# A fused transformer block with routed experts: last logits stored by two queues, first search step split, rows and last gathers in smaller pieces

## The diff under test

- The last 8 pairs' third store of logits goes by ScalarE's queue; SyncE keeps the other two, and each part is read back on its own semaphore.
- VectorE makes masks, constants and step sizes for the search between two parts of the last pair's work, not after it.
- The first search step is split: masks, signs and counts of the first 1152 (masks) and 1024 (signs) of 1408 columns come before the late logits are there, the rest after.
- Threshold to all partitions: one instruction for two.
- Comparing, prefixes, ranks and first ranks go by 2 experts, not 4. The lookup signals each half of 4 chunks; for expert 0 rows are found by halves, and gathers wait by halves.
- Rows of 3 experts, not 5, are found ahead of the expert stage.
- In the expert stage the order of turning, up, down and lookup changes; the last expert's gathers go by quarters, one among the adds of each of the last four experts; its last half is worked on in two pieces of 2 chunks.

```diff
-LOOK = 5
+LOOK = 3
...
+        PIECES = 2 * E + 1
+
+        def piece(n):
+
+            if n < 2 * E - 1:
+                return n // 2, range(4 * (n % 2), 4 * (n % 2) + 4)
+            at = 4 + 2 * (n - 2 * E + 1)
+            return E - 1, range(at, at + 2)
...
-                sp.dma_start(rest_dram[part].rearrange("e p t -> p e t"), lg[:, :, 2, pairs]
-                             ).then_inc(b_ls, 16)
+                if part == 0:
+                    sp.dma_start(rest_dram[part].rearrange("e p t -> p e t"), lg[:, :, 2, pairs]
+                                 ).then_inc(b_rs, 16)
 
             def by_group(part):
 
-                sp.wait_ge(b_ls, 48 * (part + 1))
+                sp.wait_ge(b_ls, 32 * (part + 1))
                 a, b, c = sum(PARTS[0:2 * part]), sum(PARTS[0:2 * part + 1]), sum(PARTS[0:2 * part + 2])
                 there_now = b_ll if part else b_le
                 sp.dma_start(lgs[:, a:b], ab_dram[part].rearrange("e p c t -> e (p c t)").rearrange(
                     "e (k n) -> (e k) n", k=GRP)).then_inc(there_now, 16)
+                sp.wait_ge(b_rs, 16 * (part + 1))
...
+            pe.matmul(B[4][:, 0:3 * E], ones_b[:], halves_b[:], start=True, stop=False)
+            count_columns(0, 1, range(EARLY_BLOCKS))
+            count_columns(1, 2, range(EARLY_BLOCKS))
+            count_signs(1)
+            count_columns(2, 3, range(BY_ACT // 128, BLOCKS))
+            count_columns(0, 4, range(EARLY_BLOCKS, BLOCKS))
+            count_columns(1, 5, range(EARLY_BLOCKS, BLOCKS)).then_inc(b_fo, 1)
+            sum_of_columns(1)
+            with pe.Fori(2, HI_STEPS + 1) as i:
...
-            def prefixes(g):
-
+            def prefixes(k):
+
+                g, m = k // 2, k % 2
                 if g:
                     pe.wait_ge(b_ch, 2)
                 for w, ready in enumerate((b_eq, b_gt)):
-                    for e in range(g * HE, (g + 1) * HE):
+                    for e in range(2 * k, 2 * k + 2):
...
-                last.then_inc(b_lo, 1)
+                    if c % 4 == 3:
+                        last.then_inc(b_lo, 1)
 
             prefixes(0)
             ranks_before_columns(0)
+            prefixes(1)
             prefix_changes(0)
             lookup(0)
+            ranks_before_columns(1)
             prefix_changes(1)
-            prefixes(1)
-            ranks_before_columns(1)
+            prefixes(2)
+            ranks_before_columns(2)
             lookup(1)
+            prefixes(3)
             prefix_changes(2)
+            ranks_before_columns(3)
             prefix_changes(3)
             for e in range(2, LOOK):
                 lookup(e)
...
+            for n in range(2 * E - 1):
+                e = n // 2
+                expert_up(n)
+                if n % 2 == 0:
+                    if n >= 2:
+                        expert_down(n - 1)
+                    if e + LOOK < E:
+                        lookup(e + LOOK)
+                elif e + 1 < E - 1:
+                    turn_gathered(e + 1)
                     expert_down(n - 1)
-                expert_up(n)
-                if ahead is not None:
-                    turn_gathered(ahead, (0, 1) if ahead < E - 1 else (0,))
-                if 1 <= n < 2 * E - 1:
+                    val_logits(e + 1)
+                else:
                     expert_down(n - 1)
-                if ahead is not None and ahead < E - 1:
-                    val_logits(ahead)
-                if n % 2 == 1 and n // 2 + LOOK < E:
-                    lookup(n // 2 + LOOK)
+                    turn_gathered(E - 1, (0,))
+            turn_quarter(0)
+            val_logits_of_pieces(range(0, 6), 2 * E)
+            expert_down(2 * E - 2)
+            expert_up(2 * E - 1)
             expert_down(2 * E - 1)
+            turn_quarter(1)
+            val_logits_of_pieces(range(6, 8), 2 * E + 1)
+            expert_up(2 * E)
+            expert_down(2 * E)
...
+                if t == PAIRS:
+                    act.wait_ge(s_lg, PAIRS)
+                    act.dma_start(rest_dram[1].rearrange("e p t -> p e t"), lg[:, :, 2, EARLY:PAIRS]
+                                  ).then_inc(b_rs, 16)
...
+                act.wait_ge((b_le, b_ll)[k], 32)
+                part = (slice(0, EARLY_N), slice(EARLY_N, GN))[k]
+                act.activation(prs[:, part], lgs[:, part], ACT.Exp, bias=ngown[:]).then_inc(b_ps, 1)
+
+            act.wait_ge(b_no, 1)
+            exp_part(0)
             act.wait_ge(b_in, 1)
-            act.wait_ge(b_hl, 2)
+            act.wait_ge(b_hl, 1)
             count(hi)
+            exp_part(1)
             with act.Fori(1, HI_STEPS) as i:
...
                     maxima(t)
+                    masks_and_weights()
                     invert(t)
                     keep_rest_T(t)
+                    lifts_of_steps()
                     residual(t, par)
                     stats_h1(t, par)
 
...
+            EARLY_PART, LATE_PART = slice(0, EARLY_BLOCKS * 128), slice(EARLY_BLOCKS * 128, GN)
+            dve.wait_ge(b_ps, 1)
+            dve.tensor_copy(hi[:, 0:EARLY_N], halves[:, 1, 0:EARLY_N]).then_inc(b_hl, 1)
+            dve.wait_ge(b_hl, 1)
+            count(hi, ((0, EARLY_PART), (1, EARLY_PART)))
+            dve.wait_ge(b_ps, 2)
+            dve.tensor_copy(hi[:, EARLY_N:GN], halves[:, 1, EARLY_N:GN]).then_inc(b_hl, 1)
             dve.wait_ge(b_hl, 2)
+            count(hi, (MASKS[0], (0, LATE_PART)))
+            dve.tensor_scalar(reach[:, 1, LATE_PART], hi[:, LATE_PART], cand[:, 1:2], None, ALU.is_ge
+                              ).then_inc(b_mk, 1)
             search(hi[:], thr[:, 0:1], 1, HI_STEPS)
 
 
...
-            dve.scalar_tensor_tensor(out=thr_b[:], in0=thr_i[:, 0:1], scalar=16, in1=thr_i[:, 1:2],
-                                     op0=ALU.logical_shift_left, op1=ALU.bitwise_or).then_inc(b_th, 1)
-            dve.wait_ge(b_th, 2)
-            dve.tensor_copy(spread[:].bitcast(i32), thr_b[:].to_broadcast([128, 128])).then_inc(b_sp, 1)
+            dve.scalar_tensor_tensor(out=spread[:].bitcast(i32), in0=thr_i[:, 0:1].to_broadcast([128, 128]), scalar=16,
+                                     in1=thr_i[:, 1:2].to_broadcast([128, 128]),
...
+            def find_rows(e, halves=(0, 1)):
+
+                k, n = e % 2, 2 * e + halves[-1] + 1
+                dve.wait_ge(b_lo, n)
+                for q in halves:
                     looked = looked_up(e)[q][:, 0:384].rearrange("p (c n) -> p c n", c=4)
-                    last = dve.tensor_tensor(slot[:, k, 4 * q:4 * q + 4], number_s[:, 4 * q:4 * q + 4],
-                                             looked[:, :, HALF], ALU.subtract)
-                last.then_inc(b_sl, 1)
-                dve.wait_ge(b_sl, e + 1)
-                for c in range(CH):
-                    at = (c % 4) * 96
-                    last = dve.tensor_scalar(passed[:, c, :], looked_up(e)[c // 4][:, at:at + HALF],
-                                             slot[:, k, c:c + 1], None, ALU.is_le, ALU.add,
-                                             accum_out=place[:, k, c:c + 1])
-                last.then_inc(b_pl, 1)
-                dve.wait_ge(b_pl, e + 1)
-                for q in range(2):
+                    dve.tensor_tensor(slot[:, k, 4 * q:4 * q + 4], number_s[:, 4 * q:4 * q + 4],
+                                      looked[:, :, HALF], ALU.subtract).then_inc(b_sl, 1)
+                dve.wait_ge(b_sl, n)
+                for q in halves:
+                    for c in range(4 * q, 4 * q + 4):
+                        at = (c % 4) * 96
+                        last = dve.tensor_scalar(passed[:, c, :], looked_up(e)[q][:, at:at + HALF],
+                                                 slot[:, k, c:c + 1], None, ALU.is_le, ALU.add,
+                                                 accum_out=place[:, k, c:c + 1])
+                    last.then_inc(b_pl, 1)
+                dve.wait_ge(b_pl, n)
+                for q in halves:
                     looked = looked_up(e)[q][:, 0:384].rearrange("p (c n) -> p c n", c=4)
-                    last = dve.scalar_tensor_tensor(out=row[:, e, 4 * q:4 * q + 4],
-                                                    in0=looked[:, :, HALF + 1], scalar=float(HALF),
-                                                    in1=place[:, k, 4 * q:4 * q + 4], op0=ALU.mult, op1=ALU.add)
-                last.then_inc(b_ro, 1)
+                    dve.scalar_tensor_tensor(out=row[:, e, 4 * q:4 * q + 4],
+                                             in0=looked[:, :, HALF + 1], scalar=float(HALF),
+                                             in1=place[:, k, 4 * q:4 * q + 4], op0=ALU.mult, op1=ALU.add
+                                             ).then_inc(b_ro, 1)
...
             compare(0)
+            compare(1)
             first_ranks(0)
             choose(0)
             columns_begun(0)
+            find_rows(0, (0,))
+            find_rows(0, (1,))
+            first_ranks(1)
             choose(1)
```

(155 more changed lines are left out.)

123 lines of the change are left out of this document (50 added, 73 removed).

## What the kernel has to compute

```python
# 128 images: patch embedding, class token, positions, 32 text tokens: 176 tokens of 128
h = concatenate([tok(x, W, b, cls_token, pos_emb), txt], axis=1)
h = h + attn(layernorm(h), We1, be1, We2, be2, Wk1, bk1, Wk2, bk2)  # one head, per image
h = h + ffn(layernorm(h), Wr, W1, b1, W2, b2)

def ffn(x):                                   # E, F, CAP = 8, 512, 1024
    x_flat = x.reshape(22528, 128)
    probs = softmax(x_flat @ Wr, axis=0)      # over all tokens, per expert
    vals, idx = top_k(probs.T, 1024)          # each expert picks 1024 tokens
    selected = x_flat[idx]
    u = gelu(einsum("ecd,edf->ecf", selected, W1) + b1[:, None, :])   # exact gelu
    out_e = einsum("ecf,efd->ecd", u, W2) + b2[:, None, :]
    weighted = vals[..., None] * out_e
    return zeros_like(x_flat).at[idx.reshape(-1)].add(weighted.reshape(-1, 128))
```

## Baseline

| quantity | value |
|---|---|
| median of 3 runs | 1003.22 us (1002.83 to 1004.9) |
| profiled execution's own time | 1003.29 us |
| its span | 1001.5 us |
| busy TensorE / VectorE / ScalarE / GpSimd | 899.0 / 646.1 / 711.9 / 646.5 us |
| mean granted TensorE clock | 0.933 |
| last logits kept by GpSimd | 723.21 us |
| first compare with the threshold | 777.90 us |
| gathers L1750: 64, mean 983 ns | 62.9 us |
| adding scatters L1760: 64, mean 1573 ns | 100.7 us |

### Profiler output for the unedited kernel

One profiled execution on the slowest core, in us unless ns is written; L12 is line 12 of the kernel. 1 busy time (PEld: TensorE's weight loads), 2 busy tenths in 40 slices (PEclk: granted clock), 3 DMA queues, 4 the chain that ended last, 5 costly groups with the idle time before them and its releaser, 6 DMA issues.

```text
span 1001.5 us, 25376 instructions
## 1 busy us (share of the span) xinstructions
PE 899.0 (90%) x6911; PEld 850.1 (85%) x6911; DVE 646.1 (65%) x2351; ACT 711.9 (71%) x1691; POOL 646.5 (65%) x768
## 2 busy tenths in 40 slices
PE   7999999999999999999999999999645489997742
PEld 7999999999999999999999999999534367765641
DVE  6777777777777777777777777777667824211100
ACT  4888888888888888888888888887536145543211
POOL 3766776776677677667667767765200378888884
PEclk9999999999999999999999999999955579998956
DMA  7344344334434444443443443346420013333332
GB/s 242 97 125 122 109 120 124 110 108 129 115 109 120 125 109 114 125 111 109 121 125 109 119 123 109 108 130 212 92 54 0 25 51 44 42 40 43 37 38 24
DMA packets 108512, 99.36 MB, mean 99 GB/s; under 512 B 35263, under 2 KB 90047, under 8 KB 108223
## 3 DMA queue, kind: packets, MB, share of 16 engines
q1 hardware_dynamic: 96063, 90.36, 32.0%
q0 software_dynamic: 11264, 8.40, 6.3%
q10 hardware_dynamic: 1152, 0.20, 0.1%
HBM read 70.92 MB, written 27.98 MB: 99 GB/s over the span
## 4 chain that ended last, share of the span: by engine, by line
PE 79%; POOL 9%; DVE 6%; issue 3%; DMA 1%; ACT 1%; SPq 0%; DVEq 0%; ACTq 0%; POOLq 0%
PE bank L396 11%; PE bank L397 11%; PE bank L398 11%; PE bank L624 9%; POOL out L1760 7%; PE bank L569 4%; PE bank L667 4%; PE bank L634 4%; PE bank L659 3%; PE bank L890 3%; PE bank L663 3%; PE bank L902 2%; PE bank L580 2%; PE bank L637 2%; PE bank L645 1%
## 5 line engine op out<-in xcount | busy, mean ns | idle before, releaser
L1674 POOL TENSOR_TENSOR parts<-xs,parts 128x858 fp32r<-128x858 f32 x124 | 250.4, 2019 | 13.5 <-ACT parts L935 13.2
L951 ACT ACTIVATE shared<-bank,bup_s 128x352 f32<-128x352 f32 x256 | 134.7, 551 | 33.1 <-PE bank L398 33.1
L1686 POOL TENSOR_TENSOR rs<-rs,half_s 128x3 f32<-128x3 f32 x128 | 118.7, 928 | 10.0
L396 PE MATMUL bank<-parts 128*128 128x286 f32 x384 | 121.2, 316 | 1.4 <-DVE parts L1211 1.3
L935 ACT CAST parts<-xs 128x858 fp32r<-128x858 f32 x128 | 115.7, 904 | 8.3 <-DMA xs<-in_x 4.4
L1679 POOL TENSOR_TENSOR parts<-shared,parts 128x352 fp32r<-128x352 f32 x64 | 60.9, 951 | 88.5 <-ACT parts L956 88.5
L1750 POOL DMA_INDIRECT xs<-xm_dram,row x64 | 62.9, 983 | 84.5 <-DVE row L1609 65.3
L1760 POOL DMA_INDIRECT out<-lg_y,row x64 | 100.7, 1573 | 21.9 <-issue 18.6
L398 PE MATMUL bank<-parts 128*128 128x286 f32 x384 | 113.5, 296 | 0.0
L397 PE MATMUL bank<-parts 128*128 128x286 f32 x384 | 113.1, 295 | 0.0
L976 ACT ACTIVATE xm<-h,shift,rs 128x128 f32<-128x128 f32 x192 | 94.5, 495 | 15.8 <-POOL shift L1693 15.7
(11 more groups left out here) (211 smaller groups left out, 2523.5 us busy)
## 6 DMA issues: line engine op xcount, KB each, us to landing
xs<-in_x SPq DMA_DIRECT2D x128, 429.0 KB, 3.3
w_s<-in_w SPq DMA_DIRECT2D x2, 2048.0 KB
out<-h SPq DMA_DIRECT2D x64, 56.0 KB
xm_dram<-xm SPq DMA_DIRECT2D x64, 56.0 KB
out<-h SPq DMA_DIRECT2D x64, 55.5 KB
xm_dram<-xm SPq DMA_DIRECT2D x64, 55.5 KB
shared<-in_txt SPq DMA_DIRECT2D x64, 32.0 KB, 2.9
out<-h SPq DMA_DIRECT2D x64, 32.0 KB
```

Source lines behind the costliest of these rows:

```text
L396: pe.matmul(to, w_lo, x_hi, start=start, stop=False)
L951: act.activation(hid[:, m, 0:2 * TOK], of[:, 0:2 * TOK], ACT.Relu, bias=bup_s[:, m:m + 1]).then_inc(s_ra, 1)
L1674: pool.tensor_tensor(xs_lo[:, part, :], xs[:, par, part, :], xs_hi[:, part, :].bitcast(f32), ALU.subtract).then_inc(s_xl, 1)
L1686: pool.tensor_tensor(rs[:, 1, :], rs[:, 0, :], half_s[:, 0:3], ALU.pow).then_inc(s_r[1], 1)
```

## Forecast, written ahead of the run

GpSimd's gathers and adding scatters were taken to bound the kernel from 788.97 us to the end. Savings of 1.5 + 2.5 + 2.3 - 0.5 = 5.8 us gave 997.4 us, from 995.4 to 999.6; faster 0.92.

## Timing with the edit

Run time went down by 0.58%.

The changed kernel takes 998.74 us (median of 10 runs, 997.39 to 1002.38) against 1005.53 us of the kernel before in the same comparison (10 runs, 1002.83 to 1006.63). The ratio of the mean times (999.38 to 1005.23) is 0.9942, interval 0.9929 to 0.9954: it is faster by 0.58%, or 5.8 us of 1003.22. The ratio of the two medians would be 0.9932. The profiled execution took 998.9 us with a span of 997.1 us, at a mean granted clock of 0.934.

What follows compares the result with a forecast made beforehand.

Steps and rivals of the forecast that it cites:

- the second queue for the last store: Before the search: a second queue takes the last store of logits, which the late exponential waits for, some 0.4 us earlier.
- the 1.5 us counted before the search: Before the search: earlier last store, first-step masks and products done during the wait, constants in VectorE's gaps; 1.5 us saved.
- 2.5 us with the threshold's copy: After the search, up to the first gather: less lookup, fewer comparisons, earlier ranks and one threshold copy less; 2.5 us saved.
- half a lookup: After the search: the first rows need only half a lookup, 0.70 of 1.40 us.
- four comparisons less: After the search: the first rows need half of the comparisons behind the lookup, 0.97 of 1.93 us.
- comparing two experts ahead of the ranks with the threshold's copy: After the search: two experts compared ahead of the ranks and one threshold copy left out, some 0.8 us saved.
- The wait among the last adds: GpSimd's stream: the last expert's adds wait 2.57 us for a landing; a quarter of gathers placed there gives back 2.3 us.
- Second expert's rows: GpSimd's stream: these rows come behind two more comparisons and two more rounds of ranks on VectorE; 0.5 us wait added.
- a way to the other side: GpSimd's stream: late rows, and the last quarter's gathers holding up two scatters by 3 us; about 1008 us, slower given 0.03.
- The other half of that way: Expert stage: lookups and row finding moved in among the experts reach GpSimd late, for five experts by 1.5 us each.
- The constants in the gaps of the last pair: Before the search: constants fit into VectorE's gaps in the last pair; part of the 1.5 us saved.
- "The stream does not feel" when TensorE starts: Expert stage: fewer lookups ahead let TensorE start some 4 us earlier, without effect on GpSimd's stream; nothing in the sum.

## Afterwards

### Why the prediction was right in its direction and most of its size, and where it was wrong

Forecast were 997.4 us from 1003.22, a ratio of 0.9942. Measured were the same ratio, 0.9942 (0.9929 to 0.9954), and 998.74 us against 1005.53. That the ratios agree to the last digit is luck. The step that failed is the second queue for the last store, with the 1.5 us counted before the search: the stretch gave 0.49. Against it, 0.5 us were taken off for a wait that did not come, and 0.3 us more than forecast were saved behind the search. In the traces, the stretches that the forecast speaks of gave 5.3 us (0.49, 0.08, 2.71 and 2.06), not 5.8, and the whole span 4.4.

**Main cause.** GpSimd issues 64 gathers and 64 scatters with hardly a wait between them, so the time follows its first gather, and the first gather follows the first row numbers. The main gain is that these are there 2.7 us sooner after the search. From the first compare to the first gather it took 11.07 us before and 8.36 after. With compares, prefixes and ranks by four experts put back, and the first rows found whole, the stretch was 10.99 us and the kernel took 1002.68 us against 998.37 (by the ratios' intervals, 2 to 6 us more). The forecast for this, 2.5 us with the threshold's copy, was right to 0.3 us, and in its steps too: half a lookup gave 0.60 us for 0.70, four comparisons less 0.98 for 0.97, and comparing two experts ahead of the ranks with the threshold's copy 1.12 (1.04 and 0.08) for 0.8. The copy was not put back alone.

**The wait among the last adds.** It was to give back 2.3 us, as two gathers would stand where GpSimd waited 2.57 us for a landing. That was right: with only the gathers' places put back, a wait of 2.52 us returned, the stretch from the first gather to GpSimd's last instruction went from 202.33 to 204.67 us, and the time from 998.37 to 1001.0 us. The wait alone is 2.3 us over the usual gap of 0.30.

**Second expert's rows.** The forecast took off 0.5 us for them. They were in time: GpSimd's gap before them was 0.32 us, the usual one, though the rows were ready only 0.2 us ahead. This was mis-sized by 0.5 us.

**Last piece.** That the last quarter of gathers holds up the last two scatters was seen only as a way to the other side, with 3 us, and stood in the sum with nothing. It costs 0.75 less 0.30, so 0.45 us. The other half of that way, rows found among the experts that come late, did not show: no other wait of GpSimd between its first gather and its end was over 0.4 us. Timeline after, of the last piece of work from the turned rows to the weighed result:

```profile
975.04 0.44 PE L894 MATMUL bank<-ident_s,xs 128*128 128x128 f32 x2 [1.89 <-DMA xs<-xm_dram,row]
...
975.91 1.28 ACT L1238 ACT_TABLE_LOAD   x1
...
976.41 3.05 PE L935 MATMUL bank<-numbers,w_s 128*128 128x256 f32 x8
...
977.48 1.28 ACT L1248 ACT_TABLE_LOAD   x1
...
980.39 3.75 PE L948 MATMUL bank<-w_s,shared 128*128 128x128 f32 x16 [0.94 <-ACT shared L1248]
...
984.64 0.42 DVE L1757 TENSOR_TENSOR lg_y<-lg_y,val 128x256 f32<-128x256 f32 x1
```

From the turning to the weighed result (985.06 us) it is 10.0 us. Two loads of function tables, one to the exponential and one back to gelu, take 2.56 us of ScalarE's time in it. The chain of waits goes through both, but TensorE's 8 products up run beside them until 979.46, so what they cost the piece is not shown. The Trainium skill, page "ScalarE: Activation LUTs", section "What ACT_TABLE_LOAD costs", puts the load itself at about 1283 ns; the trace agrees with 1.28 us. The same section of the Trainium skill adds about 1380 ns of drain for each switch; this trace shows none of it, as the next activation began 0.01 to 0.02 us behind the load. The 16 products down take 3.75 us, where the piece before took 2.05 for 16 of the same shape. The busy times of the two stretches, with the granted clock ahead of the DMA share:

```profile
core 0: us, PE busy (x) PEld busy (x) DVE busy (x) ACT busy (x) POOL busy (x), PEclk, DMA share, GB/s
971.10:973.20 2.10, 2.05 (x16) 1.86 (x16) 0.01 (x1) 0.00 (x0) 1.80 (x2) 1.00 0.45 62
980.39:984.20 3.81, 3.75 (x16) 3.49 (x16) 0.02 (x1) 0.00 (x0) 3.20 (x3) 0.53 0.38 34
```

The granted clock is 1.00 (2.4 GHz) in the first and 0.53 (nearly all at 1.2 GHz) in the second. It was 1.00 up to 977.0 us and 0.50 from 977.2; ahead of that TensorE had stood still for 1.70 us before 971.10 and for 1.89 us before 975.04. With 2.05 us for the products down the result would have been ready 1.7 us sooner, by an estimate from these rows, and the wait of 0.45 us would not have been there. Two of the other kernels point the same way: with the start of the search as before, and with compares by four experts, the 8 products up took 3.76 us and not 3.05, at a granted clock of 0.50, and the gap before the last two scatters was 1.43 and 1.38 us.

**Before the search.** Here the forecast failed most: 1.5 us were counted, and from the last kept logits to the first kept counts only 0.49 was saved. One step of it held: with most masks made in the wait, the late exponential is followed by the counts after 1.78 us and not 2.67, which is 0.89 saved. The failed step was "a second queue takes that store, some 0.4 us earlier". The store was issued earlier, 0.04 us after the kept logits and not 1.00, but the late exponential came later: 6.14 us after the kept logits, and 5.74 us before. With the store put back into one queue, and its own semaphore kept, it came after 5.41 us, and the whole stretch was 7.19 us. So the separate semaphore brings 0.3 us, which the forecast did not name, and the second queue takes 0.7: the read of the first part waits for the first two stores alone, and the third, issued beside them, slows them (3.0 us from issue to landing, against 2.3 with one queue). The constants in the gaps of the last pair brought this stretch nothing: made behind the loop again, with one queue, the semaphores kept and the first step whole, the exponential came after 5.34 us. The Trainium skill, page "DMA: Bandwidth & Descriptors", section "Issuing engines are not separate DMA queues", says that transfers of all issuing engines run on the same 16 DMA engines and interleave, and that issuing from several saves only the time of issue. The trace agrees that they share: from the two stores' issue to the read it is 3.74 us with two queues and 2.79 with one. Here the time of issue that was saved (0.96 us) was lost again and more.

**"The stream does not feel" when TensorE starts.** This was wrong as a statement, though it stood in the sum with nothing. With rows of five experts found ahead, GpSimd waits 3.04 and 1.56 us for the first two results, and the kernel's ratio to the one before is 0.9979 against 0.9931 (1002.56 us against 998.37, in different sets). Before, the first result was ready at 828.45 us and the first scatter began at 829.65; there were 1.2 us to spare, and the first gather moved by 2.8:

```profile
827.76 0.69 DVE L1647 TENSOR_TENSOR lg_y<-lg_y,val 128x512 f32<-128x512 f32 x1
...
829.65 1.65 POOL L1760 DMA_INDIRECT out<-lg_y,row  x1 [0.30 <-issue]
```

With five, the stream was 3.0 us longer. So without fewer rows ahead the 2.7 us from finding the first rows sooner would have been given back.

**What stays open.** The two traces differ by 4.4 us in span, the ratio says 5.8 and a second comparison of the same two kernels 6.9 (0.9931). The trace of before is of an execution of 1003.29 us, where the median of ten is 1005.53; where its other executions lose the 2 us more, no trace here shows. Nor is it shown why the end behind GpSimd's last instruction takes 8.2 to 8.4 us with every changed kernel and took 7.89 before. The new order of TensorE's work among the experts and the last half in two pieces were not put back alone, so what they bring or cost is not shown.

### What to carry to other kernels

When an engine issues one uninterrupted stream to the end, a change is worth what it takes off the way to the stream's first instruction or fills of the stream's waits; then ask who must deliver next, because an earlier start eats the slack of the next producer (1.2 us here). Work that must be done anyway belongs where the issuer waits for a landing. A store issued in a second queue can delay the part that is needed first (0.7 us here); a semaphore for each part lets the reader go as soon as its part is there (0.3 us).

### What the runs showed of the hardware beyond the forecast

- A transfer that reads back what two stores wrote (runs of 8 floats), and waits for both, started 3.74 us after their issue with a third store in another queue beside them, and 2.79 us with the third behind them in the same queue.
- A table load of ScalarE took 1.28 us, and the activation began 0.01 to 0.02 us behind it; changing the function twice in one short piece took 2.56 us of ScalarE.
- 16 products of one shape took 3.75 us at a granted clock of 0.53 and 2.05 us at 1.00. These 1.7 us in the last piece are more than the 0.45 us by which it came late.
